# First attention: the key pass in three instructions per tile over paired PSUM banks, and ScalarE function sets loaded by hand

## The edit

The five chunks of a tile of the key pass are grouped as (0, 1), (2, 3) and (4). TensorE still makes one product per chunk, but the exponential on ScalarE and the product with the gate on VectorE work on a group: one instruction reads two banks. The two banks of key scores, and the two of the gates, then hold one group at a time, so the products of the next group wait for the reader of the one before. The program order of all three engines is laid out anew around the groups. Apart from this, each block of ScalarE, in every stage, loads its set of functions by hand at its start, which removes the automatic loads; the small exponential after the logarithm goes away. (In the diff, five more blocks get one such line, with SQRT or EXP_LN.)

```diff
@@ -314,7 +314,9 @@
 
             @block.scalar
             def _(act):
+                act.preload_act_table_set(SQRT)
                 gn.scalar(act)
+                act.preload_act_table_set(SILU)
                 act.wait_ge(s_zero, 1)
                 act.wait_ge(s_w, 48)
...
@@ -453,6 +455,7 @@
 
             @block.scalar
             def _(act):
+                act.preload_act_table_set(EXP_LN)
                 act.wait_ge(s_const, 48)
                 act.wait_ge(s_turn, 1)
...
@@ -1716,8 +1724,9 @@
     OS = OW // NO
 
     SCORE_A, SCORE_B, GATE, O_BANK = range(0, 2), range(2, 4), range(4, 6), 6
-    NA, NB, WB = len(SCORE_A), len(SCORE_B), 3
-    EB = NC
+    NA, WB = len(SCORE_A), 3
+    PAIRED = ((0, 1), (2, 3), (4,))
+    NP = len(PAIRED)
 
     bias_rows = 3 * dh
     with Phase(nc, "at1") as ph:
@@ -1725,7 +1734,7 @@
         v = ph.sb("v", [128, 3, QT, dh])
         idn = ph.sb("idn", [128, 128])
         junk = ph.sb("junk", [128, GATE[-1] + 1, SW], BF16)
-        e = ph.sb("e", [128, EB, SW])
+        e = ph.sb("e", [128, L])
         w = ph.sb("w", [128, WB, L])
         vs = ph.sb("vs", [128, WB, dh])
         nmax = ph.sb("nmax", [128, QT, NC])
@@ -1739,19 +1748,18 @@
         bias = ph.sb("bias", [128, QT])
         bparts = ph.sb("bparts", [128, 128], F32R)
         bturned = ph.sb("bturned", [128, 128], F32R)
-        dpart = ph.sb("dpart", [128, WB, NC])
-        djunk = ph.sb("djunk", [128, WB, NC])
-        zero = ph.sb("zero", [128, 2])
+        dpart = ph.sb("dpart", [128, WB, NP])
+        djunk = ph.sb("djunk", [128, WB, NP])
         dsum = ph.sb("dsum", [128, WB])
         drec = ph.sb("drec", [128, WB])
         osb = ph.sb("osb", [128, NO, OS])
         ps = ph.psum("ps", [128, 8, 512])
         (s_scored, s_max_taken, s_exped, s_diff, s_ediff, s_link, s_sum, s_log, s_bias_parts, s_turn, s_turned, s_bias_out,
          s_bias_row, s_keys_scored, s_gate, s_keys_exped, s_weighted, s_values, s_output, s_output_taken, s_stored, s_dsum, s_drec, s_output_stored, s_bias_stored, s_id,
-         s_warm, s_begun, s_zero) = (ph.sem(n) for n in (
+         s_begun, s_zero) = (ph.sem(n) for n in (
              "scoresA maxed exped diff ediff link zsum lnz bparts turn turned biasout "
              "brow scoresB gate expB weighted vscaled outprod osb stored dsum drec ofree bfree id "
-             "warm begun zero").split())
+             "begun zero").split())
         s_rows = [ph.sem(f"rows{r}") for r in range(3)]
         s_ops = [ph.sem(f"ops{r}") for r in range(3)]
         n_loads = sum(len(x) for x in loads.values()) + 1
@@ -1767,6 +1775,15 @@
 
         def part(c):
             return slice(chunks[c][0], chunks[c][0] + chunks[c][1])
+
+        def paired(first, i):
+
+            return ps[:, first[0]:first[0] + len(PAIRED[i]), 0:chunks[PAIRED[i][-1]][1]]
+
+        def pair_part(ap, i):
+            n = len(PAIRED[i])
+            start, width = chunks[PAIRED[i][0]][0], chunks[PAIRED[i][-1]][1]
+            return ap[:, start:start + n * width].rearrange("p (a b) -> p a b", a=n)
 
         def nothing(*_):
             pass
@@ -1915,15 +1932,23 @@
                         pe.wait_ge(s_exped, CHUNKS * h.n + NC * t + (c + 1 + NA - banks))
                     product(score_bank(h, t, c), "q", "k", bias_rows, h.buf, t, c).then_inc(s_scored, 1)
 
-                def keys(h, t, c):
-
-                    pe.wait_ge(s_keys_exped, CHUNKS * h.n + NC * t + (c + 1))
-                    product(bank(SCORE_B, t, c), "k", "q", 128, h.buf, t, c).then_inc(s_keys_scored, 1)
-
-                def weights(h, t, c):
-
-                    pe.wait_ge(s_weighted, CHUNKS * h.n + NC * t + (c + 5 - len(GATE)))
-                    product(bank(GATE, t, c), "gj", "gi", 128, h.buf, t, c).then_inc(s_gate, 1)
+                def keys(h, t, i):
+
+                    n = NP * (QT * h.n + t) + i
+                    if n:
+                        pe.wait_ge(s_keys_exped, n)
+                    for at, c in enumerate(PAIRED[i]):
+                        last = product(ps[:, SCORE_B[at], 0:chunks[c][1]], "k", "q", 128, h.buf, t, c)
+                    last.then_inc(s_keys_scored, 1)
+
+                def weights(h, t, i):
+
+                    n = NP * (QT * h.n + t) + i
+                    if n:
+                        pe.wait_ge(s_weighted, n)
+                    for at, c in enumerate(PAIRED[i]):
+                        last = product(ps[:, GATE[at], 0:chunks[c][1]], "gj", "gi", 128, h.buf, t, c)
+                    last.then_inc(s_gate, 1)
 
                 def values(h, t, o):
@@ -1941,24 +1966,32 @@
 
                 def run(a, ta, b, tb, tiles, opening):
 
-                    for n in range(NC * tiles):
-                        k, c = n // NC, n % NC
+                    for k in range(tiles):
                         t = tb + k
                         if b:
-                            keys(b, t, c)
-
-                        if a and not (opening and b and b.n and n < NA):
-                            score(a, ta + k, c)
-                        if not b:
-                            continue
-                        if c:
-                            weights(b, t, c - 1)
-                        elif t:
-                            weights(b, t - 1, NC - 1)
-                        if c == NC - 1 and t >= 1:
+                            keys(b, t, 0)
+                        if a and not (opening and b and b.n and k == 0):
+                            for c in range(NA):
+                                score(a, ta + k, c)
+                        if b:
+                            if t:
+                                weights(b, t - 1, 2)
+                            if t >= 2:
+                                values(b, t - 2, 1)
+                            keys(b, t, 1)
+                        if a:
+                            score(a, ta + k, 2)
+                        if b:
+                            weights(b, t, 0)
+                            keys(b, t, 2)
+                        if a:
+                            score(a, ta + k, 3)
+                        if b:
+                            weights(b, t, 1)
+                        if a:
+                            score(a, ta + k, 4)
+                        if b and t:
                             values(b, t - 1, 0)
-                        if c == 1 and t >= 2:
-                            values(b, t - 2, 1)
 
                 def turn(one, h):
                     pe.wait_ge(s_bias_parts, one.n + 1)
@@ -1969,7 +2002,7 @@
                     pe.wait_ge(s_turned, one.n + 1)
 
                 def flush(two, h):
-                    weights(two, QT - 1, NC - 1)
+                    weights(two, QT - 1, NP - 1)
                     values(two, QT - 2, 1)
                     if h:
@@ -1986,21 +2019,23 @@
 
             @block.scalar
             def _(act):
+                act.preload_act_table_set(EXP_LN)
                 act.sem_inc(s_exped, NA)
-                act.sem_inc(s_keys_exped, NB)
-                act.sem_inc(s_warm, 1)
-                act.wait_ge(s_zero, 2)
+
+                def keys_exp(h, t, i):
+
+                    n = NP * (QT * h.n + t) + i
+                    act.wait_ge(s_keys_scored, n + 1)
+                    if n >= NP:
+
+                        act.wait_ge(s_weighted, n - NP + 1)
+                    act.activation(pair_part(e, i), paired(SCORE_B, i), ACT.Exp).then_inc(s_keys_exped, 1)
 
                 def run(a, ta, b, tb, tiles, opening):
                     for k in range(tiles):
                         for c in range(NC):
-                            if b:
-                                n_b = CHUNKS * b.n + NC * (tb + k)
-                                act.wait_ge(s_keys_scored, n_b + (c + 1))
-
-                                act.wait_ge(s_weighted, n_b + (c + 1))
-                                act.activation(e[:, (NC * (tb + k) + c) % EB, 0:chunks[c][1]], bank(SCORE_B, tb + k, c),
-                                               ACT.Exp).then_inc(s_keys_exped, 1)
+                            if b and c in (0, 1, 3):
+                                keys_exp(b, tb + k, (c + 1) // 2)
                             if a:
                                 act.wait_ge(s_max_taken, CHUNKS * a.n + NC * (ta + k) + (c + 1))
                                 act.activation(junk[:, (NC * (ta + k) + c) % (GATE[-1] + 1), 0:chunks[c][1]], score_bank(a, ta + k, c),
@@ -2015,9 +2050,6 @@
                     act.wait_ge(s_sum, one.n + 1)
                     act.activation(lnz[:, :], z[:, :], ACT.Ln).then_inc(s_log, 1)
 
-                    act.wait_ge(s_warm, one.n + 1)
-                    act.activation(zero[:, 1:2], zero[:, 0:1], ACT.Exp).then_inc(s_warm, 1)
-
                 def turn(one, h):
                     act.wait_ge(s_turn, one.n + 1)
@@ -2028,12 +2060,10 @@
 
             @block.vector
             def _(dve):
-                dve.sem_inc(s_weighted, 4)
```

(33 more changed lines are left out.)

## The computation

```python
attn = softmax(einsum('bhnd,bhmd->bhnm', q, k) * scale, axis=-1)
gw = softmax(einsum('bhnd,hmd->bhnm', q, gp) / t, axis=-1)
group_weight = einsum('bhnm,bhkm->bhnk', gw, gw)
attn = attn * group_weight
attn = attn / (attn.sum(axis=2, keepdims=True) + 1e-08)   # sum over the queries
out = einsum('bhnm,bhmd->bhnd', attn, v)
```

## The kernel as it stood

| | |
|---|---|
| time, median of 2 runs | 3752.88 us (3732.19 to 3773.57) |
| the profiled execution | 3727.94 us, span of its slowest core 3726.2 us |
| spans of the 8 cores | 3685.3 to 3726.2 us, granted clock 0.890 to 0.897 |
| busy over the span | PE 2878.9 us, DVE 2693.3, ACT 1918.4, POOL 965.1 |
| 1900 to 2300 us, inside this attention | PE 360.62 us, DVE 377.08, ACT 379.19, POOL 23.57 of 400; clock 0.99 |
| 2300 to 2700 us | PE 356.66 us, DVE 368.48, ACT 372.70, POOL 22.84 of 400; clock 0.97 |

### One profiled run, no edit

One profiled execution on the slowest core, in us unless ns is written; L12 is line 12 of the kernel. 1 busy time (PEld: TensorE's weight loads), 2 busy tenths in 40 slices (PEclk: granted clock), 3 DMA queues, 4 the chain that ended last, 5 costly groups with the idle time before them and its releaser, 6 DMA issues. The chain is left out here.

```text
span 3726.2 us, 41616 instructions; the slowest of 8 cores (3685.3 to 3726.2 us)
## 1 busy us (share of the span) xinstructions
PE 2878.9 (77%) x12534; PEld 1555.1 (42%) x12534; DVE 2693.3 (72%) x5601; ACT 1918.4 (51%) x4170; POOL 965.1 (26%) x973
## 2 busy tenths in 40 slices
PE   6843777777774987378998889998889878653996
PEld 4411333333332555234444444444444345442774
DVE  5745889999995334579999999999998658511341
ACT  1346333333331312389999999999998412010232
POOL 1000667777772321200000000000000032210464
PEclk9965899999997987559999999999999989775798
DMA  2134889989874045500111110111100100267351
GB/s 72 51 131 167 181 167 191 197 185 188 184 174 133 1 132 164 141 10 2 38 39 39 39 25 15 38 39 39 39 5 2 45 20 0 71 172 146 56 112 39
DMA packets 144349, 325.04 MB, mean 87 GB/s; under 512 B 61414, under 2 KB 67354, under 8 KB 130846
## 3 DMA queue, kind: packets, MB, share of 16 engines
q1 hardware_dynamic: 144124, 322.39, 36.5%
HBM read 245.36 MB, written 77.42 MB: 87 GB/s over the span
## 5 line engine op out<-in xcount | busy, mean ns | idle before, releaser
L2006 ACT ACTIVATE at_junk<-at_ps,at_nmax 128x464 bf16<-128x464 f32 (+1 forms) x1080 | 695.1, 668 | 89.1 <-DVE at_nmax L2083 88.6
L2083 DVE TENSOR_REDUCE at_nmax<-at_ps 128x1 f32<-128x464 f32 (+1 forms) x1080 | 681.1, 634 | 75.3 <-PE at_ps L1901 74.9
L2052 DVE SCALAR_TENSOR_TENSOR at_w<-at_ps,at_e 128x464 f32<-128x464 f32 (+1 forms) x1080 | 675.4, 628 | 61.4 <-issue 21.6
L2002 ACT ACTIVATE at_e<-at_ps 128x464 f32<-128x464 f32 (+1 forms) x1080 | 586.6, 547 | 76.2 <-PE at_ps L1901 73.3
L1901 PE MATMUL at_ps<-at_k,at_q 96*128 96x464 f32 (+1 forms) x1080 | 502.0, 478 | 150.0 <-ACT at_junk L2006 92.5
L661 POOL TENSOR_TENSOR ss_read<-ss_state,ss_cb 128x768 f32<-128x768 f32 x288 | 520.5, 1809 | 180.1 <-DMA ss_cb<-c_rows 145.3
L733 ACT ACTIVATE ss_ps<-ss_dt,ss_a_rate 128x768 f32<-128x768 f32 x288 | 260.5, 905 | 485.1 <-DVE ss_state L787 480.5
L696 PE MATMUL ss_ps<-ss_read,ss_idn 128*128 128x512 f32 (+1 forms) x1152 | 440.7, 507 | 63.1 <-POOL ss_read L661 62.4
L1901 PE MATMUL at_ps<-at_q,at_k 128*128 128x464 f32 (+1 forms) x1080 | 457.7, 425 | 30.7 <-ACT at_e L2002 26.2
L1888 POOL TENSOR_SCALAR at_vs<-at_v,at_drec 128x32 f32<-128x32 f32 x216 | 78.3, 363 | 1343.0 <-DVE at_drec L2067 1343.0
L1901 PE MATMUL at_ps<-at_gi,at_gj 128*128 128x464 f32 (+1 forms) x1080 | 415.4, 385 | 1.2 <-DVE at_w L2052 1.0
(11 more groups left out here) (241 smaller groups left out, 3742.8 us busy)
## 6 DMA issues: line engine op xcount, KB each, us to landing
ss_cb<-c_rows SPq DMA_DIRECT2D x576, 192.0 KB
split<-qk_p SPq DMA_DIRECT2D x12, 1152.0 KB, 7.5
at_q<-split SPq DMA_DIRECT2D x36, 288.0 KB
at_k<-split SPq DMA_DIRECT2D x36, 288.0 KB
u<-ci_ut SPq DMA_DIRECT2D x6, 1152.0 KB, 4.2
si_ut<-u SPq DMA_DIRECT2D x2, 3456.0 KB, 15.2
dt<-si_dt SPq DMA_DIRECT2D x6, 1152.0 KB
du<-si_ut SPq DMA_DIRECT2D x6, 1152.0 KB
```

The costliest lines, as they stand in the source:

```text
L2002: act.activation(e[:, (NC * (tb + k) + c) % EB, 0:chunks[c][1]], bank(SCORE_B, tb + k, c), ACT.Exp).then_inc(s_keys_exped, 1)
L2006: act.activation(junk[:, (NC * (ta + k) + c) % (GATE[-1] + 1), 0:chunks[c][1]], score_bank(a, ta + k, c), ACT.Exp, bias=nmax[:, ta + k, c: ...
L2052: dve.scalar_tensor_tensor(w[:, t % WB, part(c)], bank(GATE, t, c), 1.0, e[:, (NC * t + c) % EB, 0:chunks[c][1]], ALU.mult, ALU.mult, accu ...
L2083: dve.tensor_reduce(nmax[:, ta + k, c:c + 1], score_bank(a, ta + k, c), AX.X, ALU.max, negate=True).then_inc(s_max_taken, 1)
```

## On the chip

Run time went up by 4.1%.

| | before | after |
|---|---|---|
| median of the runs | 3739.12 us (10 runs) | 3947.84 us (11 runs) |
| ratio of undisturbed runs | 1 | 1.0407, 95% interval 1.0355 to 1.0459 |
| a tile in the steady part of the attention | 5.72 us | 6.41 us |
| from one head to the next, core 2, mean of six | 112.8 us | 124.6 us |

The kernel became slower by 4.1%, where 3740 us and no change had been forecast.

A forecast was written before the change was run, and what follows sets the result against it. VectorE was taken to set the attention's pace; +48 us for the ring, -32 and -15 for loads, -5 other stages, +5 first and last heads made +1 us. Predicted 3740 us, 8 in 10 between 3660 and 3805.

The forecast's parts named there:

- What bounds the kernel before: Steady part of the attention: VectorE sets the pace with no gap left, at 5.65 us per tile.
- What the wide instructions save: Steady attention: two instructions fewer per tile on VectorE and ScalarE, each worth 0.07 us; VectorE then needs 5.5 us.
- the length of the ring: Key pass in the steady attention: exponential, products, next exponential take 5.9 us per tile, +48 us over some 190 tiles.
- The term for the last head: First and last heads of the attention: +5 us, since the ring is bare there.
- The loads: Function-set loads removed: -32 us for 12 heads, -15 in the stage preparing the scan; rest of the stages -5.
- The way to the other side: Attention: waits of score-pass and key-pass rings add up, tile 6.4 us, +143 us, about 3835 us; chance of slower 0.15.
- the key ring: Key pass: two-bank exponential, two products, next exponential, with score-pass work behind; 5.65 us per tile without waits, about 6.0 with.

## Afterwards

### Why the prediction was wrong

**The main cause.** The change took the kernel from double-buffered single banks to groups of two banks, each held until one reader of the whole group is through, with a program order laid out around the groups, and together they cost 0.69 us per tile of 5.72. TensorE works in program order, so a product that waits for a held group also holds the products behind it, and these feed the other pass. With the chunk-wise kernel and nothing but the loads by hand, the tile stayed at 5.72 us and the ratio was 0.9898. With the two-bank multiplication alone undone it was 6.65 us, with the two-bank exponential alone undone 6.49 us, and with both in force 6.41 us. With narrow instructions but the same holding it was 6.56 us and the ratio 1.054. So it isn't the wide instruction. The trace shows what is waited for: gate products that start 0.06 us after the end of a multiplication over two banks, and key products that wait for the exponential over two banks. In the last head, where the key pass runs alone, a tile went from 4.18 to 5.44 us, and was 4.89 us with the two-bank multiplication undone and 5.27 us with the two-bank exponential undone, each with its products moved back in the order too, so each half has its share. TensorE's order decides how much is lost beside the score pass: with the value products moved into a gap and the gate products behind the last score product, and every group still held, the tile was 6.15 us and the ratio 1.022. The two halves were undone with the products moved back in TensorE's order, and no run kept the new order with each bank released by itself, so the 0.69 us aren't split further than that.

**What bounds the kernel before: right in part.** The prediction read VectorE as gap-free at 5.65 us per tile. The trace has 5.72 us, and in 40.02 us of seven tiles VectorE is busy for 40.02 us. That is why fewer instructions looked like a gain. Its own terms, ten times 0.56 us and 0.15 us, add up to 5.75 us and not to 5.65. And ScalarE is as full in the same stretch (40.00 us), so that VectorE alone sets the pace isn't shown.

**What the wide instructions save: right, and small.** A wide multiplication is followed by the next instruction after 1.04 us, two narrow ones after twice 0.56 us, so one removed instruction is worth 0.08 us where 0.07 was estimated. The wide exponential took 0.94 us where 0.95 was estimated.

**The step that failed: the length of the ring.** The prediction saw that single-held key banks make a ring of exponential, key products, exponential, put its length at 5.65 us without waits and about 6.0 with TensorE's other work, and took 5.9 us. Measured were 6.41. In the ring that set the time neither wide exponential is a member. It goes through both wide multiplications, through the gate products that wait for each of them (1.21 and 1.17 us from the start of the multiplication), and through what stands behind these in TensorE's order, the value products (0.62 us) and the score products. The prediction summed one ring and left out the gates, which the same change made single-held too. The second effect is that the rings are coupled: each move in TensorE's order that shortened the tile uncovered another ring, of 6.15 to 6.30 us. The experiments' own forecasts failed in the same manner, with 5.95 forecast and 6.29 measured, and 5.78 forecast and 6.15 measured, because each followed one ring only.

**The term for the last head failed too.** The prediction counted some 190 tiles at the steady rate and 5 us more for the first and the last head together. The scaling on GpSimd comes 216 times, 12 heads of 18 tiles, and on core 2 of the kernel before it runs from 1632.7 to 2934.9 us, so the attention is longer than the 1200 us it was read as. In the last head the key pass runs alone; its last 17 intervals grew from 70.4 to 94.3 us (core 0), 24 us where 5 had been counted. From one head to the next it was 11.8 us more on core 2 (112.8 to 124.6, 14.0 on core 1). Eighteen times 0.69 us make 12.4 of it, and the loads gave back 2.5, so the change of heads itself takes some 1.9 us more; what lengthens it wasn't isolated. From the first to the last scaling, core 0 took 1304.8 us before and 1469.4 after, 165 us more. The measured rise (0.0407 of some 3730 us) is 152 us; 4.1 us of the difference is the stage that prepares the scan (85.3 to 81.2 us on core 2), and the rest wasn't followed.

**The loads: right in kind, somewhat too high.** The prediction took 52 us off for them (12 heads at its 2.8 us are 34 us, where it wrote 32). Loading the sets by hand in the kernel before, with nothing else changed, gave 1.0%, about 38 us: 2.5 us per head instead of 2.8, some 30 us, and 5.6 us in the stage that prepares the scan where 15 were expected. There the loads were back to back with long instructions, 0.1 us of idle time ahead of them, and yet their going left ScalarE waiting for TensorE instead, 13.7 us where it had been 6.3. The Trainium skill, in "ScalarE: Activation LUTs", section "Rules for kernel authors", advises the one set that holds both exponential and logarithm, for one load and not two. The traces agree: the attention had 24 loads before, and one with that set loaded by hand.

**The way to the other side was named.** It had waits of two rings adding up, because instructions of 1 us hold back the maxima, to a tile of 6.4 us and 3835 us. The tile came out at 6.41 us. Its reason holds only in part: with every instruction back at one bank and the groups still held, the tile was 6.56 us, so the long instructions weren't what cost, and a part of the hit is luck. It got too small a chance, because the sum was made for the key ring and the gates were in neither.

### To carry to other kernels

When instructions are widened over more PSUM banks out of the same eight, the price is a buffer: count the fixed part saved (here 0.08 us per instruction removed) against every producer that now waits for the whole group, and follow every ring through each engine's program order, for all kinds of banks, before summing one. If an in-order engine feeds several rings, keep work that nobody waits for out from behind a wait; 0.62 us of it was worth -0.12 or +0.61 us per tile by its place alone. The loads of function sets and the regrouping were separate changes, one a gain of 1.0% and the other a loss, and should be timed apart.

### What was not expected of the hardware

- One instruction reads two PSUM banks without a loss of rate: 942 ns for 928 columns on ScalarE against 550 for 464, and on VectorE 1.11 us against 0.63.
- A load of a function set took 1.28 us and nothing more: in the kernel before, a load started at 2301.31, and the logarithm behind it at 2302.60. The Trainium skill, in "ScalarE: Activation LUTs", section "What ACT_TABLE_LOAD costs", has the same 1283 ns and a drain of about 1380 ns with it. In this trace the instruction before had ended at 2301.29, so no drain of that size shows, and the measurement decides.
- The period of a tile in the steady part is the same to 0.04 us from tile to tile in every one of these kernels on one core at a granted clock near 1.00, so that an effect of TensorE's order of 0.1 us per tile is read from one trace.
